# Waiting by half slots, a tile moved between queues, and an earlier clear in layer 1 of a graph network

## What was changed

GpSimd's wait for a free slot is split in two: ahead of tile 0 of a slot it waits for the batch that holds the last tile of the first half (7 tiles) of the slot's former use, and ahead of tile 7 for the batch that holds its last tile. SyncE no longer fetches the tile at position 46 of the very first half round; GpSimd gathers it with the others (ScalarE's tile of that half round was gathered by GpSimd already). The counts that TensorE waits for follow from that. The table is cleared in three pieces: VectorE clears the first plane's columns from 6,528 on when TensorE has made the last node group, and the first 6,528 after the stores; ScalarE clears the second plane as soon as the last statistics are there, ahead of its work for layer 1.

```diff
+        STAGED = at_node[0]
+        assert STAGED <= RANKS
...
             def fetch_row1(i, k):
-                sp.wait_ge(stage_loaded[1], 16 * (2 * i + k + 1))
+                sp.wait_ge(stage_loaded[1], 16 * (2 * i + k))
...
             bg_load(1, 0)
-            stage_rows(1, 0)
             sp.wait_ge(tables_stored, 32)
             sp.dma_start(rank_row, rank_rows[0:NT].rearrange("(a t) -> a t", a=1)).then_inc(ranks_loaded, 16)
-            fetch_row1(0, 0)
             stage_rows(1, 1)
             tiles_round(0, store=False, load=False)
...
                 first = isinstance(i, int) and i == 0
-                if q >= 2:
-                    pool.wait_ge(batch_made, NBT * i + (TQ * (q - 1) - 1) // BT + 1)
-                elif not first:
-                    pool.wait_ge(batch_made, NBT * (i - 1) + (IT + TQ * (q - 1) - 1) // BT + 1)
                 pool.sem_inc(gate, 1)
                 for k in range(n):
+                    if k in (0, KH):
+                        last = TQ * (q - 2) + (KH if k == 0 else TQ) - 1
+                        if q >= 2:
+                            pool.wait_ge(batch_made, NBT * i + last // BT + 1)
+                        elif not first:
+                            pool.wait_ge(batch_made, NBT * (i - 1) + (IT + last) // BT + 1)
+                        pool.sem_inc(gate, 1)
                     at = (TQ * q + k) % HALF
-                    if at == SP_AT or (at == ACT_AT and not (first and q < QS // 2)):
+                    if at in (SP_AT, ACT_AT) and not (first and q < QS // 2):
                         continue
...
-                    return 16 * (here * uses - (0, 0, 1, 1, 3)[(q + 1) // 2])
-                return 16 * (here * QS // 2 - 4) * i + 16 * (1 + here * uses - (0, 0, 2, 2, 4)[(q + 1) // 2])
+                    return 16 * (here * uses - (0, 0, 0, 0, 2)[(q + 1) // 2])
+                return 16 * (here * QS // 2 - 4) * i + 16 * (2 + here * uses - (0, 0, 2, 2, 4)[(q + 1) // 2])
...
-                    if u % HALF == SP_AT:
-                        pe.wait_ge(row1_fetched[u // HALF], 16 * P * (i + 1))
+                    if first and u < HALF:
+                        pass
+                    elif u % HALF == SP_AT:
+                        pe.wait_ge(row1_fetched[u // HALF], 16 * P * (i + (u > HALF)))
                         rows = sp_rows[u // HALF]
-                    elif u % HALF == ACT_AT and not (first and u < HALF):
+                    elif u % HALF == ACT_AT:
...
+            act.wait_ge(n_mv[0], GB * NG)
+            act.activation(acc[:, 1, :].rearrange("p (b r) -> p b r", r=P),
+                           ones[:, :].unsqueeze(1).broadcast_to([P, RANKS // P, P]), ACT.Identity, scale=0.0
+                           ).then_inc(acc_cleared, 1)
...
+            dve.wait_ge(n_made[0], NQ * NG)
+            dve.memset(acc[:, 0, STAGED:], 0.0).then_inc(acc_ready, 1)
             for s in range(2):
                 dve.wait_ge(n_stored[0][s], 32 * (NG // 2))
+            dve.memset(acc[:, 0, 0:STAGED], 0.0).then_inc(acc_ready, 1)
             dve.tensor_copy(iota_ps, iota[:, :]).then_inc(acc_ready, 1)
-            for k in range(KD):
-                dve.memset(acc[:, k, :], 0.0).then_inc(acc_ready, 1)
...
-            dve.wait_ge(acc_ready, 1)
+            dve.wait_ge(acc_ready, 3)
             make_hot(0, 0)
-            dve.wait_ge(acc_ready, 1 + KD)
+            dve.wait_ge(acc_cleared, 1)
             tiles_round(0)
```

More of the change, by code:

```diff
@@ L357, in gnn_kernel @@
         idx1_ready = sem("idx1_ready"); r_gathered = [sems(f"r_gathered{k}_", 2) for k in range(2)]
-        hot1_made = sem("hot1_made"); batch_made = sem("batch_made"); acc_step = sem("acc_step"); acc_ready = sem("acc_ready")
+        hot1_made = sem("hot1_made"); batch_made = sem("batch_made"); acc_step = sem("acc_step"); acc_ready = sem("acc_ready"); acc_cleared = sem("acc_cleared")
         ranks_copied = sem("ranks_copied"); ranks_loaded = sem("ranks_loaded")
```

## What the kernel has to compute

```python
msgs = x[src]
summed = jax.ops.segment_sum(msgs, dst, num_segments=num_nodes)
counts = jax.ops.segment_sum(jnp.ones((edge_index.shape[1],), x.dtype), dst, num_segments=num_nodes)
agg = summed / jnp.maximum(counts, 1.0)[:, None]
out = agg @ W_l.T + b_l
out = out + x @ W_r.T
out = jax.nn.relu(out)
x = _layernorm(x + out + x)
```

## Where the time went without the edit

| what | value |
|---|---|
| time, median of 3 (lowest to highest) | 4510.07 us (4500.88 to 4513.09) |
| the profiled execution: its time, its span | 4500.77 us, 4498.9 us |
| GpSimd busy | 3241.0 us, 72% |
| VectorE busy | 2443.8 us, 54% |
| TensorE busy (matmul) | 1821.6 us, 40% |
| ScalarE busy | 400.6 us, 9% |
| GpSimd's gathers of layer 1: number, busy time, idle time before them | 1504, 1422.0 us, 543.4 us |

### One profiled run, no edit

The page is one execution under the profiler, slowest core; times in us unless marked ns, Lnnn a source line. Parts: engine busy times, 40 slices in busy tenths (PEclk is TensorE's granted clock), DMA queues, the critical chain, the costliest instruction groups (busy, mean ns, idle before and its releaser), DMA issues. The chain is left out here.

```text
span 4498.9 us, 68574 instructions
## 1 busy us (share of the span) xinstructions
PE 1821.6 (40%) x9371; PEld 1529.3 (34%) x9371; DVE 2443.8 (54%) x9895; ACT 400.6 (9%) x1027; POOL 3241.0 (72%) x3460
## 2 busy tenths in 40 slices
PE   6401111111112000000095466666666667666578
PEld 6400100101001000000053465556555566565567
DVE  2206666566556656656666354444444444445458
ACT  2100100101101000000042000000000000000015
POOL 6677777777777777777575667777777777777764
PEclk7555655655555555555598688887888877878889
DMA  9803343333333322323474334444444443444448
GB/s 340 342 26 114 98 133 91 110 115 97 119 100 97 101 78 86 95 70 90 128 236 143 111 111 115 124 124 125 126 125 125 126 125 111 125 125 125 123 146 282
DMA packets 347768, 582.95 MB, mean 130 GB/s; under 512 B 103744, under 2 KB 251687, under 8 KB 329665
## 3 DMA queue, kind: packets, MB, share of 16 engines
q0 software_dynamic: 130752, 257.65, 21.4%
q1 hardware_dynamic: 160159, 182.70, 13.0%
q10 hardware_dynamic: 56418, 138.83, 8.2%
HBM read 412.11 MB, written 166.73 MB: 129 GB/s over the span
## 5 line engine op out<-in xcount | busy, mean ns | idle before, releaser
L660 POOL DMA_INDIRECT sb_lower<-x,sb_idx_tiles x1504 | 1422.0, 945 | 543.4 <-issue 456.2
L660 POOL DMA_INDIRECT sb_big<-zu_rows,sb_idx x1531 | 1448.1, 946 | 483.9 <-issue 466.7
L960 PE MATMUL ps_V<-sb_lower 128*128 128x128 f32 x6252 | 1026.0, 333 | 642.9 <-DMA sb_lower<-x,sb_idx_tiles 505.3
L960 PEld LDWEIGHTS ps_V<-sb_lower 128*128 128x128 f32 x6252 | 968.8, 243 | 712.0 <-DMA sb_lower<-x,sb_idx_tiles 555.2
L1677 DVE TENSOR_TENSOR sb_big<-ps_V,sb_big 128x256 f32 x1563 | 662.5, 424 | 877.5 <-PE ps_V L960 711.0
L852 PE MATMUL ps_T<-sb_ident,sb_lower 128*128 128x128 f32 x392 | 98.4, 342 | 1099.6 <-ACT sb_tileT L1041 558.1
L852 PEld LDWEIGHTS ps_T<-sb_ident,sb_lower 128*128 128x128 f32 x392 | 63.7, 178 | 1122.7 <-ACT sb_tileT L1041 563.6
L1457 DVE TENSOR_TENSOR sb_big<-ps_V,sb_big 128x2176 f32<-128x2176 f32 x46 | 111.5, 2424 | 594.3 <-DMA sb_big<-zu_rows,sb_idx 594.3
L1498 DVE TENSOR_TENSOR_SCAN sb_big<-ps_E,sb_big 128x34 f32<-128x34 f32 x2944 | 355.1, 201 | 1.6
L1448 DVE TENSOR_TENSOR_SCAN ps_V<-ps_V,sb_big 128x34 f32<-128x34 f32 x2944 | 354.2, 202 | 0.0
L893 PE MATMUL ps_T<-sb_ident,sb_scratch 128*64 128x128 f32 x4 | 1.1, 421 | 773.9 <-DVE sb_scratch L1529 773.9
(11 more groups left out here) (270 smaller groups left out, 2052.8 us busy)
## 6 DMA issues: line engine op xcount, KB each, us to landing
sb_lower<-x SPq DMA_DIRECT2D x3840, 1.0 KB
sb_lower<-x ACTq DMA_DIRECT2D x3712, 1.0 KB
rows<-sb_big ACTq DMA_DIRECT2D x46, 1224.0 KB, 5.1
z_at_start<-sb_big ACTq DMA_DIRECT2D x46, 1088.0 KB, 9.1
sb_big<-z_at_start SPq DMA_DIRECT2D x46, 1088.0 KB, 5.1
sb_zx<-zu_rows SPq DMA_DIRECT2D x2816, 0.2 KB
sb_lower<-in_x_dram SPq DMA_DIRECT2D x36, 768.0 KB
own<-sb_lower SPq DMA_DIRECT2D x28, 896.0 KB, 5.6
```

The source lines that it names most:

```text
L660: pool.indirect_dma_start(to, None, table, bass.IndirectOffsetOnAxis(ap=index.bitcast(U32), axis=0), **more).then_inc(done, 16)
L960: mm = pe.matmul(tile_sums[m % 2][j][:, h, :], rows[:, h * P:(h + 1) * P], tile_hot[m % 2][:, j, :], start=True, stop=True)
```

## Expected

GpSimd's row gathers, one per 1.25 us, were taken to bound layer 1, so only its standstills and added work count. Savings of 7.6 + 26 + 26 - 1.2, about 58 us, gave 4452 us, range 4435 to 4485.

## Timing with the edit

New time over old: 0.9878, so faster.

The time is 4449.97 us (median of 4, 4444.86 to 4469.8) against 4511.02 us for the kernel before beside it (median of 4, 4500.88 to 4513.09): a ratio of 0.9878, with a 95% interval of 0.9856 to 0.9900, so about 55 us by the ratio.

A forecast was written before the change was run, and what follows sets the result against it.

The forecast's parts named there:

- GpSimd's gathers pace the stage: Layer 1 of the graph network: GpSimd starts one row gather every 1.25 us, some 1,500 in a row; everything behind follows.
- the 27.5 us wait: GpSimd's longest wait for TensorE, 2560 to 2600: SyncE's load follows three row fetches; dropping the first saves about 25 to 27.
- the added gather: GpSimd, layer 1: one more gather, for the tile SyncE no longer fetches, adds 1.25 us.
- 33 short waits: GpSimd's other waits for TensorE, 31.7 us in all, at most 3.3 us each; waiting in halves removes some 26 us.
- the 7.6 us at the start: GpSimd's 7.93 us standstill at 2435, put down to VectorE's second clearing lasting until 2429.0; clearing earlier saves 7.6 us.
- ScalarE's clear has slack: ScalarE, ahead of its own row fetch: an added clearing of some 13 us, which the fetch's slack in round 0 absorbs.

## Review

### Why the prediction was right, and where its parts were not

The prediction was 4452 us, 4435 to 4485; the kernel takes 4449.97 us. The main cause of the 54.7 us that the gather stage of layer 1 lost (1946.4 to 1891.7 us, from the first gather to the first window copy) is that GpSimd, which paces the stage, no longer stands still, and two parts of the change bring nearly all of it. The wait in halves alone takes the stage down by 27.8 us (kernel 4473.54 us), the tile moved off SyncE alone by 21.9 us (4478.88 us), both together by 54.1 us (4452.83 us), and with the clear it is 0.6 us less again, which one trace of each can't tell from nothing. Against the kernel before, the time has a ratio of 0.9878.

- **That GpSimd's gathers pace the stage: right.** After the change 1,505 gathers follow each other at 1.25 us, start to start, with no wait above the ordinary 0.3 us gap. 1,505 times 1.25 us, and 9.8 us at the end for the last additions, is 1891 us: the whole stage, to within 1 us.
- **That the 27.5 us wait comes from SyncE, three row fetches ahead of a load: right.** TensorE stood 39.4 us at the start of the second round, for rows that SyncE asked for only 172.5 us into the stage. The prediction had them asked for near 2525 us, 122 us into the stage; with the whole change it was 122.6 us, and neither engine waited. With the tile moved alone they were asked for 129.3 us into it, and GpSimd's wait fell from 27.5 to 3.7 us; the 3.4 us of that above the ordinary gap went only with the halves beside it. The estimate was 25 to 27 us, less 1.2 us for the added gather; on top of the halves the move was worth 1918.6 - 1892.3 = 26.3 us net.
- **That halves remove some 26 of 31.7 us in 33 short waits: right in mechanism, the term over-sized.** Each of those waits holds the 0.3 us that lie between any two gathers, so 33 x 0.3 = 9.9 us were never to be had, and the term was 21.8 us. In fact 19 of the 33 were nothing but that gap; the other 14 came to 25.8 us, and the longest was 2.79 us, not the 3.3 us that the prediction gives. With halves alone, no wait past the long one is above 0.3 us.
- **That the 7.6 us at the start are the early clear's: wrong in its cause.** The idle time of 7.93 us followed a late clear and went when the clear came early, but it went as well when the clear stayed late: to 1.6 us with the halves alone, and to 1.2 us with the halves and the tile moved. The prediction took the whole wait for the price of the clear; it was the price of the clear together with a wait for four batches where two would do. Without the halves, the early clear took the wait away and gave 6.0 of its 7.6 us back at the late load, and the kernel's time did not move measurably (ratio 0.9988, interval 0.9967 to 1.0009).
- **That ScalarE's clear has slack: right.** It was put at 13 us, for which no row ahead of the prediction stands; it took 10.76 us, and its row fetch began 6.4 us after the first gather against 6.5 us before.

Three terms of 7.6, 26 and 26 us less 1.2 gave 58 us; what the trace before has above the gap, 7.6, 21.8 and 27.2 less 1.2, is 55.4 us, against 54.7 us in the stage, where the idle time at the end grew by 0.8 us. The forecast was thus close as a sum, and one of its three terms carried the wrong name. That the time landed within 2 us of 4452 us is luck: the stage lost some 4 us less than the forecast has, and single executions range from 4444.86 to 4469.8 us.

The parts do not simply add because a late event stood behind them. As long as SyncE's load came at 170 us and more into the stage, most of what was won in the first round was waited for at the second. The clear alone, which won 7.6 us at the start, shows a wait of 33.47 us there. The halves alone won 6.3 us at the start and still wait 28.05 us; what they gain at the load is that the gather behind it comes 14.3 us after its issue and not 21.1 us. Taken alone, the halves, the tile and the clear give 27.8, 21.9 and 4.3 us, and that this sums to 54.0 us is a coincidence: beside the halves the tile gives 4.4 us more than alone, and beside both the clear 3.7 us less.

On SyncE's queue, a tile fetched row by row took 51 us to issue, and a tile gathered by GpSimd costs GpSimd 1.25 us: the issuing was the cost, and it delayed an unrelated load behind it. The Trainium skill, "DMA: Bandwidth & Descriptors", section "Issuing engines are not separate DMA queues", calls the time that a sequencer takes to initiate a DMA usually small relative to the DMA itself. No run here gives the time from issue to landing of one such row, so for a single row that is not tested; what the trace shows is that 128 issues of 0.40 us add up to those 51 us in the queue.

### What to carry to other kernels

Look at what stands behind a row-by-row fetch in the same in-order queue: the fetch itself may be off the critical path, and the next engine's input behind it may not. Before a wait is priced, subtract the gap that the engine leaves between two such instructions anyway, and ask whether two parts of a change could each remove it alone; if so, only one of them will be paid. A gain ahead of an event whose time another queue sets is mostly lost there (6.0 of 7.6 us with the early clear alone), so look at the later event first.

### What the runs showed that was not expected

VectorE's clears of 12,672 columns took 10.62 us each while GpSimd's gathers ran on, at 1.25 us from start to start through both. The Trainium skill, "SBUF — State Buffer", section "Who interferes with whom", states that a VectorE instruction with at most one SBUF input and outside its two-port modes does not contend with GpSimd; the trace agrees, with 1.25 us per gather during the clears and after them.

ScalarE cleared the same 12,672 columns in 10.76 us, by busy time as fast as VectorE to within 2%. VectorE's two clears follow each other at 13.21 us, start to start, so at this size an idle ScalarE is no worse a place for a clear.

Ahead of each large clear VectorE shows 2.6 us of idle time that no wait explains. Ahead of the clear of 6,144 columns it is 1.22 us; in all three cases that is 0.20 to 0.21 ns per column, so it grows with the clear and may belong to it. The 2.18 us ahead of the clear of 6,528 columns do not fit that, but that clear also waits for the stores. What it is stays open; no run was made for it. A clear on VectorE is better priced from start to start than by its busy time.
